# Delta stage: a solve's small matmuls spread between others, and one product replaced by a turn on VectorE

**Profiler page.** How to read it: one execution, slowest core, us unless ns; L and a number is a source line. 1 busy time by engine, 2 the same in 40 slices (tenths; PEclk the granted TensorE clock), 3 DMA queues, 4 the chain that set the end, 5 groups by cost and what they waited for, 6 DMA issues and landing times. The chain is left out here.

```text
span 2069.3 us, 42263 instructions
## 1 busy us (share of the span) xinstructions
PE 1580.2 (76%) x15901; PEld 1118.1 (54%) x15901; DVE 1222.8 (59%) x2456; ACT 846.0 (41%) x2334; POOL 740.2 (36%) x1053
## 2 busy tenths in 40 slices
PE   5878951566024689889888988898899888837998
PEld 2443331455012467667666766776677667724555
DVE  6774159111545467678677767777786776323444
ACT  2225910112013455555565556555655654211111
POOL 5001002555010454465356445644663565220000
PEclk9999975777557799899899999999999999667999
DMA  6000020454413335645554565556554644221111
GB/s 208 1 2 2 1 70 4 126 153 128 164 19 102 107 84 121 145 112 122 129 145 115 119 135 132 114 134 135 130 121 115 152 114 91 54 46 31 38 38 43
DMA packets 373730, 196.58 MB, mean 95 GB/s; under 512 B 237475, under 2 KB 354083, under 8 KB 371488
## 3 DMA queue, kind: packets, MB, share of 16 engines
q1 hardware_dynamic: 364576, 180.36, 35.8%
q0 software_dynamic: 4608, 9.44, 1.5%
q10 hardware_dynamic: 4352, 4.20, 0.6%
HBM read 121.79 MB, written 72.03 MB: 94 GB/s over the span
## 5 line engine op out<-in xcount | busy, mean ns | idle before, releaser
L1475 PE MATMUL d_big<-all_xn_t,d_w 128*128 128x512 f32 x512 | 274.3, 675 | 39.2 <-DVE d_conv L1690 22.9
L1690 DVE SCALAR_TENSOR_TENSOR d_conv<-d_big,d_cw,d_conv 128x1023 f32<-128x1023 f32 (+2 forms) x192 | 244.0, 1271 | 31.6 <-ACT d_conv L1858 29.2
L2044 POOL TENSOR_TENSOR d_y<-d_y,all_xn 128x256 f32<-128x256 f32 x128 | 113.8, 889 | 237.5 <-DVE d_y L1837 126.6
L1475 PEld LDWEIGHTS d_big<-all_xn_t,d_w 128*128 128x128 f32 x512 | 103.6, 218 | 143.5 <-issue 122.3
L1661 PE MATMUL d_big<-d_wo,d_yt 128*128 128x256 f32 x512 | 126.1, 391 | 27.4 <-DMA d_yt<-turned_y_scratch 26.5
L1858 ACT ACTIVATE d_conv<-d_big,d_cw 128x1024 f32<-128x1024 f32 x64 | 71.3, 1114 | 164.9 <-PE d_big L1475 83.7
L2225 PE MATMUL e_gu<-all_xn_t,e_up_w 128*128 128x512 f32 x272 | 121.9, 602 | 15.2 <-DMA e_dn_w<-in_L_ffn_Wd 15.2
L1958 ACT COPY d_ys<-d_big 128x128 f32<-128x128 f32 x256 | 62.1, 269 | 172.7 <-PE d_big L1623 140.5
L1594 PE MATMUL d_big<-d_w,all_xn_t 128*128 128x256 f32 x512 | 121.7, 386 | 0.0
L1661 PEld LDWEIGHTS d_big<-d_wo,d_yt 128*128 128x128 f32 x512 | 95.6, 196 | 41.0 <-issue 21.1
L1737 DVE SCALAR_TENSOR_TENSOR d_AI<-d_big,d_b_col,d_decay 128x256 f32<-128x256 f32 x256 | 105.9, 476 | 18.0 <-PE d_big L1488 14.7
(11 more groups left out here) (333 smaller groups left out, 3951.0 us busy)
## 6 DMA issues: line engine op xcount, KB each, us to landing
turned_kq_scratch<-d_turned SPq DMA_DIRECT2D x32, 512.0 KB
d_kq_tok<-turned_kq_scratch SPq DMA_DIRECT2D x128, 128.0 KB
turned_v_scratch<-d_turned SPq DMA_DIRECT2D x16, 1024.0 KB
d_vs<-turned_v_scratch SPq DMA_DIRECT2D x64, 256.0 KB
turned_y_scratch<-d_yx SPq DMA_DIRECT2D x128, 128.0 KB
d_yt<-turned_y_scratch SPq DMA_DIRECT2D x128, 128.0 KB
d_w<-in_L_attn_W_qkvz SPq DMA_DIRECT2D x16, 768.0 KB
l_gu<-in_L_ffn_gate_up_proj SPq DMA_DIRECT2D x48, 192.0 KB
```

What stands on the lines that cost most here:

```text
L1475: mm = pe.matmul(big[0][:, c, :], w_sb[par][:, k, n * DK:(n + 1) * DK], xn_t[:, k, c * 512:(c + 1) * 512], start=(k == 0), stop=(k == KD - 1))
L1690: dve.scalar_tensor_tensor(conv[:, sh:T], src[:, 0:T - sh], cw[:, bass.ds(g, 1), COLUMN_OF[j], 3 - sh], conv[:, sh:T], ALU.mult, ALU.add). ...
L2044: pool.tensor_tensor(part, part, zs[:, t, :], ALU.mult).then_inc(s["yg_s"], 1)
```

**Timings so far.**

| what | before |
|---|---|
| time, median of 3 | 2067.59 us (2066.78 to 2070.78) |
| the profiled execution, its time and its span | 2071.03 us, 2069.3 us |
| busy shares over the span, PE, DVE, ACT, POOL | 76%, 59%, 41%, 36% |
| TensorE busy from 1103 to 1174 us (one group of the delta stage) | 62.53 of 71.00 us |
| VectorE, ScalarE, GpSimd busy in it | 51.65, 39.68, 36.11 us |
| granted TensorE clock in it, as a share of full speed | 0.93 |
| packets of all DMA queues, and those under 512 B | 373,730 and 237,475 |

**Computes.**

```python
attn = -(einsum('bhcid,bhcjd->bhcij', k_beta, k) * decay_mask)   # strictly lower
attn, _ = scan(_correct_row, attn, arange(1, chunk_size))        # forward substitution
attn = attn + eye(chunk_size)
value_corrected = einsum('bhcij,bhcjd->bhcid', attn, v_beta)
k_cumdecay = einsum('bhcij,bhcjd->bhcid', attn, k_beta * g_exp[..., None])
...
v_prime = v_c - einsum('bhld,bhde->bhle', kcd_c, state)
out = inter + einsum('bhij,bhjd->bhid', intra, v_prime)
new_state = state * gel_c[..., None] + einsum('bhld,bhle->bhde', k_c * kd_c, v_prime)
...
core = _rmsnorm(core * silu(z), norm_weight)
out = core.reshape(Bx, Sx, VAL_DIM) @ W_out
```

**Modification.** In each group the small matmuls l0p and l0y are cut into four parts of 32 matmuls, with other matmuls between some of the parts. The product l0x is gone: VectorE turns the blocks of Y, three of the four, into Xc, two of them ahead of l1p and the third ahead of l2p. The outputs y are written by GpSimd's norm step straight into the buffer that is sent, go through device memory in long runs, and are turned by VectorE after they come back. The turned values are staged in the buffer vs, not in the one of queries and keys. The solved blocks come back in 8 transfers and not in 12. The subtraction of shift moves from VectorE to GpSimd. All five lists of steps change; all of a group's block solves now stand in the group before. The core of the diff:

```diff
@@ -1174,40 +1174,39 @@
 
 
 SP_ORDER = steps_of("""
-    this solved, v_in; next kq_out 0, kq_in 0; prev y_out 0; next kq_out 1; this weights; next kq_in 1, rows; prev y_in
-    0, y_out 1; next blocks; prev y_in 1, wo; next v_out
+    this solved, v_out; prev y_out 0; next kq_out 0; prev y_in 0; next kq_in 0; this v_in; next rows, kq_out 1, kq_in 1;
+    this weights; prev y_out 1; next blocks; prev y_in 1, wo
 """)
 
 PE_ORDER = steps_of("""
-    next proj 0 0; prev ks 7; next proj 0 1; this gates 0; prev iv 6; this gates 1, gates 2; prev qs 7, y 7; next proj 1
-    0, proj 1 1; this l0p; prev iv 7; this l0y, l0x; next proj 2 0, proj 2 1; this l1p, gates 3, l1y; next products 0;
-    this l2p 0, l2p 1; next proj 3 0; this l2y 0; next products 1; this l2y 1; next products 2; this y 0; next products
-    3; this kv 0; next proj 3 1; this ks 1, iv 0, qs 1, y 1; prev out_mm 0 0; this kv 1, iv 1, ks 2; prev out_mm 0 1;
-    this y 2, qs 2, kv 2, iv 2, ks 3, qs 3, y 3, kv 3, iv 3, ks 4, qs 4, y 4, kv 4, iv 4, ks 5, qs 5, y 5, kv 5, iv 5;
-    prev out_mm 1 0; this ks 6; prev out_mm 1 1; this y 6, qs 6, kv 6
+    next proj 0 0; prev ks 7; next proj 0 1; this gates 0; prev iv 6, y 7; this gates 1; prev qs 7; this l0p 0, l0p 1,
+    l0p 2; next proj 1 0; this l0p 3; next proj 1 1; prev iv 7; this l0y 0, l0y 1, gates 2, l0y 2, l0y 3; next proj 2 0;
+    this l1p; next proj 2 1; this gates 3, l1y; next products 0; this l2p 0, l2p 1; next proj 3 0, products 1; this l2y
+    0; next products 2; this l2y 1; next products 3; this y 0; next proj 3 1; this kv 0; prev out_mm 0 0; this ks 1, iv
+    0, y 1, qs 1, kv 1, iv 1, ks 2, qs 2, y 2, kv 2, iv 2, ks 3, qs 3, y 3, kv 3, iv 3, ks 4; prev out_mm 0 1; this y 4,
+    qs 4, kv 4, ks 5, iv 4, y 5, qs 5, kv 5; prev out_mm 1 0; this iv 5, ks 6; prev out_mm 1 1; this y 6, qs 6, kv 6
 """)
 
 DVE_ORDER = steps_of("""
-    next shift 0, tap 0 1, tap 0 2; prev r 7; next tap 0 3; prev gather 6; next shift 1; this qe; next kq_turn 0; prev
-    y_turn 0; next tap 1 1; this l0p; next tap 1 2; prev gather 7; next tap 1 3; this l0x; next kq_turn 1; this l1p;
-    next tap 2 1, tap 2 2; this l1y; next tap 2 3; this l2p; next kb, products 0; this l2y; next products 1, products 2;
-    this state 0; prev y_turn 1; this r 1; next products 3; this gather 0, state 1, gather 1, r 2; prev out_mm 0 0; next
-    tap 3 1; this state 2, r 3, gather 2, state 3, r 4, gather 3, state 4, r 5, gather 4; prev out_mm 0 1; this state 5;
-    next v_turn 0, tap 3 2; this r 6; next tap 3 3; this gather 5; prev out_mm 1 0; this state 6; next v_turn 1; prev
-    out_mm 1 1
+    this qe, v_turn 1; prev r 7; next tap 0 1, tap 0 2, tap 0 3; prev gather 6; next shift; this l0p; next kq_turn 0;
+    prev gather 7; next tap 1 1, tap 1 2, tap 1 3; this l0x; prev y_turn 0; next kq_turn 1; this l1p; next tap 2 1, tap
+    2 2; this l1y; next tap 2 3, kb; this l2p; next products 0, products 1; this l2y; next products 2, products 3; this
+    state 0, r 1, gather 0; prev out_mm 0 0; this state 1, r 2, gather 1, state 2, r 3, gather 2, state 3, gather 3, r
+    4; next tap 3 1; prev out_mm 0 1; this state 4, r 5; prev y_turn 1; this state 5, gather 4; next tap 3 2; this r 6;
+    next tap 3 3; this gather 5; next v_turn 0; this state 6; prev out_mm 1 0, out_mm 1 1
 """)
 
...
 POOL_ORDER = steps_of("""
-    this solve 1, solve 2, solve 3, solve 4; next cross; prev gate 3, gate 4, gate 5, norm 0, yn 0, gate 6; this kb,
-    kout, vs 0; prev wo; this vs 1; prev gate 7, norm 1, yn 1; this gate 0, gate 1, gate 2; next solve 0
+    prev gate 4, gate 5, norm 0; next gdiff; prev yn 0, gate 6; this kout; prev wo, gate 7; next cross; this vs 0, vs 1;
+    next kb; prev norm 1, yn 1; this gate 0, gate 1; next solve 0, solve 1, solve 2, solve 3, solve 4; this gate 2, gate
+    3
 """)
 
 
...
@@ -1379,18 +1378,19 @@
                 sp.wait_ge(s["sol_s"], g + 1)
                 sp.sem_inc(s["order"], 1)
                 if not at(g, 0):
-                    sp.wait_ge(s["x0_mm"], g)
+                    sp.wait_ge(s["y0_mm"], g)
                     sp.sem_inc(s["order"], 1)
-                    sp.wait_ge(s["y_in"], g * 16 * 12)
-                sp.dma_start(solved_dram.rearrange("k m a i j -> (k m) (a i j)"), blk_ty[:, :, :, :].rearrange("p a i j -> p (a i j)")
+                    sp.wait_ge(s["y_in"], g * 16 * NBLK)
+                sp.dma_start(solved_dram.rearrange("k m i a j -> (k m) (i a j)"), blk_ty[:, :, :, :].rearrange("p i a j -> p (i a j)")
                              ).then_inc(s["sol_out"], 16)
                 sp.wait_ge(s["sol_out"], g * 16 + 16)
                 for k in range(NBLK):
                     own = slice(BL * k, BL * k + BL)
                     if k % 2 == 0:
-                        sp.dma_start(X0[own, :, :], solved_dram[k, :, 0].rearrange("m i j -> i m j")).then_inc(s["y_in"], 16)
-                    sp.dma_start(Y0[own, :, BL * (k % 2):BL * (k % 2) + BL], solved_dram[k, :, 1].rearrange("m j i -> j m i")
-                                 ).then_inc(s["y_in"], 16)
+                        sp.dma_start(XY[own, :, 0:2 * BL], solved_dram[k].rearrange("m i a j -> i m (a j)")).then_inc(s["y_in"], 16)
+                    else:
+                        sp.dma_start(XY[own, :, 2 * BL:3 * BL], solved_dram[k, :, :, 1].rearrange("m i j -> i m j")
+                                     ).then_inc(s["y_in"], 16)
 
             def kq_out(g, par, a):
 
...
@@ -1420,14 +1420,11 @@
                 if not at(g, 0):
                     sp.sem_inc(s["order"], 1)
                     sp.wait_ge(s["v_in"], g * 64)
-                sp.dma_start(v_dram.rearrange("q r b n -> (q r) (b n)"), turned[:, :, :, :].rearrange("p b a r -> p (b a r)")
+                sp.dma_start(v_dram.rearrange("q r b n -> (q r) (b n)"), vs[par][:, :, :, :].rearrange("p b a r -> p (b a r)")
                              ).then_inc(s["v_out"], 16)
 
             def v_in(g, par):
 
-                if not at(g, 0) and not at(g, 1):
-                    sp.wait_ge(s["r_s"], g * 14 - 14)
-                    sp.sem_inc(s["order"], 1)
                 sp.wait_ge(s["v_out"], g * 16 + 16)
                 for b in range(NQ):
                     sp.dma_start(vs[par][QB * b:QB * b + QB, :, :, :].rearrange("p q a r -> p q (a r)"),
@@ -1435,23 +1432,19 @@
 
             def y_out(g, par, b):
 
-                sp.wait_ge(s["y_x"], g * 2 + b + 1)
+                sp.wait_ge(s["yn_s"], g * 2 + b + 1)
                 if not (at(g, 0) and b == 0):
                     sp.sem_inc(s["order"], 1)
-                    sp.wait_ge(s["yt_in"], g * 128 + 64 * b)
-                for q in range(NQ):
-                    sp.dma_start(y_dram[q].rearrange("e r n -> r e n"), yx[QB * q:QB * q + QB, :, :, :].rearrange("p e a r -> p e (a r)")
-                                 ).then_inc(s["y_out"], 16)
+                    sp.wait_ge(s["yx_in"], g * 128 + 64 * b)
+                sp.dma_start(y_dram.rearrange("q r e n -> (q r) (e n)"), yx[:, :, :, :].rearrange("p e a r -> p (e a r)")
+                             ).then_inc(s["y_out"], 16)
 
             def y_in(g, par, b):
 
-                if not (at(g, 0) and b == 0):
-                    sp.wait_ge(s["out_mm"], g * 4 + 2 * b)
-                    sp.sem_inc(s["order"], 1)
-                sp.wait_ge(s["y_out"], g * 128 + 64 * b + 64)
-                for q in range(NQ):
-                    sp.dma_start(yt[:, :, QB * q:QB * q + QB], y_dram[q].rearrange("e r (a n) -> (e r) a n", n=QB)
-                                 ).then_inc(s["yt_in"], 16)
+                sp.wait_ge(s["y_out"], g * 32 + 16 * b + 16)
+                for e in range(NQ):
+                    sp.dma_start(yx[QB * e:QB * e + QB, :, :, :].rearrange("p q a r -> p q (a r)"),
+                                 y_dram[:, :, e, :].rearrange("q r n -> r q n")).then_inc(s["yx_in"], 16)
 
             weights(0, 0, 0)
             weights(0, 1, 1)
...
-            def l0p(g, par):
-
-                pe.wait_ge(s["y_in"], g * 16 * 12 + 16 * 12)
-                if not at(g, 0):
-                    pe.wait_ge(s["ys_s"], g * NM)
-                small()
-                for t in range(NM):
+            def l0p(g, par, i):
+
+                if i == 0:
+                    pe.wait_ge(s["y_in"], g * 16 * NBLK + 16 * NBLK)
+                    if not at(g, 0):
+                        pe.wait_ge(s["ys_s"], g * NM)
+                    small()
+                for t in range(4 * i, 4 * i + 4):
                     for q in range(NQ):
                         own = slice(QB * q, QB * q + QB)
                         mm = pe.matmul(bank[2][own, t * BL:(t + 1) * BL], AI[par][own, t, 0, own], X0[own, t, :],
                                        start=True, stop=True, skip_group_check=True)
-                mm.then_inc(s["p0_mm"], 1)
-
-            def l0y(g, par):
-
-                pe.wait_ge(s["p0_s"], g + 1)
-                small()
-                for t in range(NM):
```

(111 more changed lines are left out.)

5 lines of the change are left out of this document (3 added, 2 removed).

**Outcome.**

| | before | after |
|---|---|---|
| median of 10 runs | 2066.84 us (2059.66 to 2074.55) | 1996.52 us (1982.12 to 2025.68) |
| span of the profiled execution | 2069.3 us | 1991.4 us |
| packets of all DMA queues | 373,730 | 227,797 |
| packets and MB of queue 8, instructions | 123, 2.02 | 111, 1.82 |

What follows compares the result with a forecast made beforehand. The prediction took TensorE to bound the delta stage; its terms summed to 5.6 us saved a group, 90 us over 16 groups, giving 1978 us, between 1930 and 2035 us.

Steps and rivals of the forecast that it cites:

- TensorE is the bound, so what shortens its chain is worth its length, 16 times: Delta stage: TensorE busy 62.53 of 71.00 us in one group, no other engine above 51.65; savings on its chain count fully.
- The sum: Per group: 1.9 us from l0x, about 3 stop, 1.5 clock, 0.5 waits, less 1.3 new waits, giving 5.6 us.
- Most of the stop in l0y goes, 3 us a group: TensorE's 4.17 us issue stop amid l0y's small matmuls mostly goes, as larger matmuls between parts give time to fetch instructions.
- l0x brings 1.9 us: Behind l0y on TensorE: the product l0x, 1.90 us a group, goes wholly.
- New waits of 1.3 us: Charged per group: some 0.5 to 1 us wait for l1p on Xc, plus a further wait somewhere from new orders.
- The copies were foreseen at 577 ns: Making Xc ahead of l1p: ScalarE's copies take 577 ns each, before a turn on VectorE.
- the turn was put at 0.62 us: VectorE's turn into Xc: about 0.62 us, half the 1238 ns of a turn of twice the elements.
- The clock gives 1.5 us: Eight projection matmuls behind the stop take 5.75 us, not 3.60, as the clock fell; 1.5 us a group comes back.
- Waits for P0 and the solved blocks, 0.5 us: TensorE's waits for P0 and solved blocks, 1.4 us a group together, shrink by 0.5 us a group.
- Long runs for y are not the bound: Transfers of outputs y: long runs spare packets, but DMA is not the bound; no gain counted.

**Why the prediction was right in size and wrong in some of its parts.**

The forecast was 1978 us, a gain of 90 us; measured were 1996.52 us, a gain of 70. The main cause of these 70 us is the place of l0p, the first product of the solve. In the new order it runs ahead of two projection steps (its last part between the two) and the second product, l0y, behind them, where before l0p, l0y and the third product l0x stood in a row behind both steps. Putting only that back (with VectorE's step that makes P0 of l0p's result), in a kernel with the parts of l0p and l0y in one piece and l0x back on TensorE, which is as fast as the change, took the ratio from 0.9630 to 0.9914. That is 2.8 points of the 3.5 that the change brought. In the profiles a group then took 71.0 us in place of 66.1: issue waits rose from 2.6 to 4.4 us, l0y waited 1.2 us for P0, and the mean granted clock fell from 0.97 to 0.93. The two steps were moved together, so their shares are not separated, and the place of l0p was not put back in the change itself, with its cuts and its turn.

The rest can come in two ways. With the parts in one piece and l0x on TensorE, it comes from fetching the values back later, so that they do not run during these products: fetching them early again cost 1.4 points there, and moving this transfer alone in the kernel before brought 1.45% (2029.36 us). In the change itself fetching them early cost nothing (0.9610), so there the cuts and the turn make up for it. With l0p and the transfer both put back, the parts in one piece and l0x on TensorE, the ratio was 1.0037: nothing of the gain was left.

Step by step:

- *TensorE is the bound, so what shortens its chain is worth its length, 16 times.* Right: TensorE is busy 61.4 of the 66.29 us of a group now (859.26 us in 14 groups), and a group took 70.70 us. The sum had 5.6 us a group, the trace shows 4.4; the start of the stage (first projection to first l0p, 74.4 to 67.8 us) and its end (last l0p to the end of the last output product, 88.5 to 84.5 us) gave some 10 us more in the profiled execution.
- *Most of the stop in l0y goes, 3 us a group.* Right in size: issue waits fell from 4.9 to 1.1 us a group. Its reason was half right. The prediction had the larger matmuls between the parts of l0p and l0y do it, and of these the ones that count most are the two projection steps between the two products, not those within a product. With the parts of each in one piece again and l0x back, the kernel still had 0.9630, and l0y had 0.3 us of issue waits a group. A stop was left behind it, in l0x (1.8 us a group). The later transfer of the values was no term of the prediction.
- *l0x brings 1.9 us.* As a gain that adds to the others this step failed. Its matmuls are gone, but VectorE's turn in its place made l1p, the next product of the solve, wait 1.4 us, and the next projection waits 1.4 us for the taps that stand ahead of the turn in VectorE's order. With the product put back alone the ratio was 0.9749, 1.0 point worse; with the product back and the parts in one piece there is no net loss (0.9630 against 0.9654, intervals that overlap).
- *New waits of 1.3 us.* Mis-sized: the waits for the taps, the turn, the 64-block form of Xc and the state are 19.9 + 19.5 + 5.3 + 3.4 = 48.1 us in 14 groups, 3.4 a group; in the kernel before, the like waits were 0.2 us in all. The copies were foreseen at 577 ns and took 573; the turn was put at 0.62 us and took 0.70. What was left out is ScalarE's other work: before, it sat idle 31.6 us in 14 groups ahead of the copies, now 1.0 us. In the undisturbed group l0y ends at 829.3 us, and the copies begin at 832.0 us.
- *The clock gives 1.5 us.* Part of it: the mean granted clock over the 14 groups rose from 0.92 to 0.97. The group shown without a stop ran at 1.00 and took 64.10 us; in another the stop stood in l2p, half clock followed it, and the group took 71.90 us. The runs do not price the clock by itself.
- *Waits for P0 and the solved blocks, 0.5 us.* Too small: 10.3 + 8.8 us in 14 groups before became 0 + 3.0, 1.2 us a group, and the 8.3 us for the outputs' transfer went too.
- *Long runs for y are not the bound.* Right: with the runs of 128 bytes put back the ratio was 0.9657.

So the total came out near partly by luck, with errors against each other: the new waits took 3.4 us a group and not 1.3, the waits for P0, the solved blocks and the outputs gave back more than the 0.5 us counted, and the values' transfer and the place of l0p were not counted by themselves.

The fine cuts and the turn are not without effect; it depends on the rest. With the values fetched early they are worth 1.6 points (0.9771 without them, 0.9610 with them), with the values fetched late none. Undoing either alone cost 1%, undoing both cost nothing. Why the two do not add is not settled. In each of these kernels the stops stand at other places (l0x, l1y, l2p), and how often half clock follows them differs.

What TensorE waits for in a stop stands in no line of the profile, but the times of the DMA packets in the traces show it. In the kernel before, a packet of 16,384 bytes landed on queue 8, the queue of instructions, at 1202.11 us, and the stop of 4.17 us in l0y ended at 1203.49 us; between the matmuls of l0y the program has no wait. In the eleven traces together, over the 14 groups of each, there are 165 stops of more than 0.4 us between two matmuls of the same source line. Every one of them ended 1.2 to 1.7 us after such a packet had landed. With 80 to 92 of these packets in the 14 groups, chance would put about one stop in twenty there. In the kernel before, these stops are 62.7 of the 68.0 us of issue waits. Two of them that follow each other in one group lie 128 matmul records apart (82 + 1 in l0y and 3 + 42 in l0x, with l0p and the transfer put back); with the weight loads and one semaphore instruction between them these are 256 instructions, 64 bytes each of 16,384. So a stop ends with a refill of TensorE's instructions. What fills the time from landing to restart is not shown, and what makes a refill late is shown only in part: moving a transfer alone shortened the stops.

The Trainium skill, "Runtime: NRT & Kernel Launch", section Instruction fetch mechanics, says that a sequencer refills its instruction memory in blocks of 16 KiB through a DMA queue of its own and that crossing a block is mostly hidden. The packet size agrees; that it is hidden does not hold here, with 62.7 us of such stops in 14 groups before.

**What to carry to other kernels.**

Where a timeline shows a long issue wait inside a run of very small matmuls, look first at what stands in a row with them and which large transfers run just then: putting a few microseconds of large matmuls between the dependent halves, or moving one transfer in the queue's list, may be worth more than removing some of the small matmuls. Whether such a stop is a wait for instructions can be seen in the packets of the instruction queue: here each ended just behind one. An engine's product that moves to another engine's chain is only saved if the consumer does not end up waiting for that chain. When several parts are changed at once, undo them together as well as one at a time: here either one alone pointed to 1% each, and both together to nothing.

**What the runs showed of the hardware that was not expected.**

TensorE ran out of instructions in runs of very small matmuls: its stops there ended 1.2 to 1.7 us after a packet of 16,384 bytes on the instruction queue had landed. Their length follows the transfers of another queue. In the kernel before, moving 1 MB of fetches behind another transfer took the wait ahead of l0y from 3.7 to 1.1 us a group, with TensorE's list unchanged. And a stop is dearer than its length: one of 3.99 us in l2p, with half clock (0.50) behind it, stood in a group of 71.90 us, against 64.10 us for a group without a stop. By the lengths of the projections, some 1.7 of these 7.8 us belong to another stretch of half clock ahead of the stop (2.86 and 2.75 us against 1.98 and 1.89), an estimate.
